# Merging the edge sort of a graph transformer into its embedding stage

**Trace summary.** The page is one execution under the profiler, slowest core; times in us unless marked ns, Lnnn a source line. Parts: engine busy times, 40 slices in busy tenths (PEclk is TensorE's granted clock), DMA queues, the critical chain, the costliest instruction groups (busy, mean ns, idle before and its releaser), DMA issues. The chain is left out here.

```text
span 2568.3 us, 33773 instructions
## 1 busy us (share of the span) xinstructions
PE 2266.1 (88%) x12706; PEld 2009.2 (78%) x12706; DVE 1584.8 (62%) x2594; ACT 999.8 (39%) x1550; POOL 254.1 (10%) x258
## 2 busy tenths in 40 slices
PE   6789999995996999952699999996989999989898
PEld 5679999995874778742588888874779999978697
DVE  7456566657867888752699999976733333335422
ACT  3113222325754544410588888862112222221120
POOL 0457760000000000002000000002100000000000
PEclk9999999998997999955799999997999999999899
DMA  3341111113431000076454554316411211134213
GB/s 111 104 155 39 40 41 44 66 46 124 134 120 58 1 9 9 23 249 248 148 212 174 184 188 173 139 50 221 150 50 38 68 43 38 54 113 140 103 55 136
DMA packets 105171, 263.09 MB, mean 102 GB/s; under 512 B 17663, under 2 KB 44662, under 8 KB 104606
## 3 DMA queue, kind: packets, MB, share of 16 engines
q1 hardware_dynamic: 94190, 239.92, 27.0%
q0 software_dynamic: 10816, 20.99, 2.9%
HBM read 295.69 MB, written 84.53 MB: 148 GB/s over the span
## 5 line engine op out<-in xcount | busy, mean ns | idle before, releaser
L2172 DVE TENSOR_TENSOR ex_wl<-ex_raw,ex_wh 128x1024 fp32r<-128x1024 f32 x324 | 375.7, 1219 | 60.0 <-ACT ex_wh L2239 59.1
L2239 ACT ACTIVATE ex_wh<-ex_raw 128x1024 fp32r<-128x1024 f32 x324 | 328.9, 1058 | 94.7 <-DMA ex_raw<-in_experts 59.9
L1464 DVE TENSOR_TENSOR m_kvf<-m_bank,m_bkv 128x256 f32<-128x256 f32 (+1 forms) x160 | 67.9, 425 | 222.5 <-PE m_bank L1369 209.7
L1130 POOL DMA_INDIRECT scratch_slots<-pay,idx x160 | 199.3, 1245 | 58.0 <-issue 58.0
L1369 PE MATMUL m_bank<-m_w_lo,xh 128*128 128x256 f32 (+1 forms) x1280 | 178.3, 281 | 0.0
L1369 PE MATMUL m_bank<-m_w_hi,xl 128*128 128x256 f32 (+1 forms) x1280 | 177.0, 280 | 0.0
L1369 PE MATMUL m_bank<-m_w_hi,xh 128*128 128x256 f32 (+1 forms) x1280 | 176.9, 281 | 0.0
L1630 PE MATMUL gl_bank<-gl_gh,gl_al 125*125 125x512 f32 x400 | 158.6, 397 | 8.0 <-DVE gl_al L1798 8.0
L1369 PEld LDWEIGHTS m_bank<-m_w_lo,xh 128*128 128x128 f32 (+1 forms) x1280 | 163.9, 186 | 0.1
L1369 PEld LDWEIGHTS m_bank<-m_w_hi,xl 128*128 128x128 f32 (+1 forms) x1280 | 162.3, 186 | 0.0
L1369 PEld LDWEIGHTS m_bank<-m_w_hi,xh 128*128 128x128 f32 (+1 forms) x1280 | 161.4, 186 | 0.0
(11 more groups left out here) (418 smaller groups left out, 5201.5 us busy)
## 6 DMA issues: line engine op xcount, KB each, us to landing
ex_raw<-in_experts SPq DMA_DIRECT2D x324, 512.0 KB
raw<-in_qkv SPq DMA_DIRECT2D x48, 512.0 KB, 6.8
xr<-scratch_res SPq DMA_DIRECT2D x45, 512.0 KB
scratch_res<-xr SPq DMA_DIRECT2D x36, 512.0 KB
ex_xr<-scratch_seats SPq DMA_DIRECT2D x27, 512.0 KB, 3.7
scratch_served<-ex_y SPq DMA_DIRECT2D x27, 512.0 KB, 2.6
scratch_at<-xr SPq DMA_DIRECT2D x48, 209.0 KB, 2.4
o_ar<-scratch_at SPq DMA_DIRECT2D x18, 512.0 KB, 5.1
```

Source lines behind the costliest of these rows:

```text
L1130: e.indirect_dma_start(dram["slot_rows"], bass.IndirectOffsetOnAxis(idx[:, k:k + 1].bitcast(U32), 0), pay[:, k, :], None).then_inc(scat.se ...
L1464: e.tensor_tensor(f, bank[KVB + s % 3][0:r, 0:W2], bkv[0:r], ALU.add)
L2172: return e.tensor_tensor(wl[:, n % RING], raw[:, unit[1]], wh[:, n % RING].bitcast(F32), ALU.subtract)
L2239: e.activation(wh[:, n % RING], raw[:, unit[1]], ACT.Copy).then_inc(high.sem)
```

**Timings so far.**

- time, median of 3 runs: 2573.24 us (2568.94 to 2573.39)
- profiled execution, its own time and span: 2570.46 us, 2568.3 us
- PE, DVE, ACT, POOL busy in the span: 88%, 62%, 39%, 10%
- scatters on GpSimd (160), busy and idle before them: 199.3 us, 58.0 us
- mean granted TensorE clock, share of full speed: 0.943
- first load of the embedding issued: 92.14 us
- last store of the embedding issued: 172.60 us
- first work of the stage after the attention: 603.57 us

**Task.**

```python
edge_index = jnp.stack([src, dst])                 # 2 x 20000, nodes 0..1249
xn = _layernorm(x, axis=-1)                        # 1250 x 1024
x1 = xn @ W1 + b1                                  # embedding, 1250 x 512
# four gated layers: degrees and messages by segment_sum over the edges
x = x + concat([x1, gnn_out]) + linear_attention(xn[None])[0]   # the "first attention"
x = x + moe(layernorm(x))
xn = _layernorm(x)
# W[row, col] += edge_weight, for all edges
x = x + (xn @ W.T + bias) + linear_attention_relu(xn[None])[0]
x = x + gated_mlp(layernorm(x))
```

**Modification.**

`graph_sort` and `embed` become one stage, `sort_and_embed`. The one-hots are laid bucket by bucket (102 buckets, of which 100 are used), in nine pieces of 12. For each group of three buckets TensorE multiplies by the triangular matrix with one row more, which gives the column counts too; ScalarE copies the result; VectorE multiplies it by the one-hot; TensorE adds the products up in PSUM by an identity. These steps are issued between the eight parts of the embedding's products in chunks 0 to 5. The counts go through DRAM to lie across the partitions. The transposed one-hots are held in a ring of four pieces of 16 columns, in rows of 125 contiguous edges, and the gathers run in chunks 6 to 8. The weights of the embedding are loaded within the stage; those of the attention once the last gather is done. The ring of input chunks is four deep instead of five. All 160 scatters run beside the attention.

```diff
 
-def embed(nc, tag, xh, xl, x_dram, w_dram, bias_dram, x1, res, beside, raw, first, then):
-    RING = 5
-    with Phase(nc, tag) as p:
+def sort_and_embed(nc, xh, xl, x_dram, w_dram, bias_dram, x1, res, dram, idx, pay, spill, raw, then, xa):
+    RING, PB, HR, LR, QC, TR, SHIFT = 4, 12, 3, 4, 16, 4, 17
+    NB = 102
+    NP = -(-NB // PB)
+    OVER = -(-2 ** SHIFT // TP)
+    GROUPS_AT, SUMS_AT = range(0, 5), range(1, 6)
+    TURN_AT = {4: range(0, 2), 5: range(2, 4), 6: range(4, 7), 7: range(7, 10)}
+    GATHER_AT = {6: range(0, 4), 7: range(4, 7), 8: range(7, 10)}
+    assert all(v * OVER >> SHIFT == v // TP for v in range(N)) and EP < P and EK < 256 and EP < 256 and EK % QC == 0
+    with Phase(nc, "em") as p:
...
+        PIECES, QS = range(NP), range(EK // QC)
+        wide = lambda i: min(PB, NB - i * PB)
+        groups = [(i, j) for i in PIECES for j in range(wide(i) // 3)]
+        last = lambda i: (i, wide(i) // 3 - 1)
...
+        first = Ahead(p, raw.rearrange("p s (h n) -> p (s h) n", n=NH), U, "first")
         w = Resident(p, KC, NH, first.raw, KC, first)
-        ahead, next_dram = Ahead(p, raw, [2, 0, 1]), then
...
+        hot = sb("hot", [EP, HR, PB, EK], BF16)
+        loc = sb("loc", [EP + 1, LR, PB, EK], BF16)
+        hot_t = lambda q: raw.bitcast(BF16)[0:NBUCK, q % TR, 0:QC * EP]
...
+        pg = p.ctx.enter_context(nc.psum_tensor("em_pg", [P, 1024], F32))
+        got = pg[0:EP, 0:4 * EK].rearrange("p (k f) -> p k f", f=4)
+        part = pg[0:EP, 512:512 + 3 * EK]
+        pn = pg[:, 1000:1004]
+        slot = lambda c: xa[:, c % RING] if c % RING < RING - 1 else xb
...
+            def load_hot(q):
+                if q >= TR:
+                    e.wait_ge(*gathered[q - TR])
+                e.dma_start(hot_t(q), dram["keys"][q:q + 1].broadcast_to([NBUCK, QC * EP])).then_inc(keys_in[q % TR].sem, 16)
+            e.dma_start(src[:], dram["src"]).then_inc(e_in.sem, 16)
+            e.dma_start(dst[:], dram["dst"]).then_inc(e_in.sem, 16)
+            e.dma_start(wgt[:], dram["edge_weight"]).then_inc(e_in.sem, 16)
+            load(0)
+            load(1)
+            for u in U:
+                first.load(e, w_dram, u)
+            load(2)
             e.dma_start(bias[:], bias_dram.broadcast_to([P, NH])).then_inc(ld.sem, 16)
-            for c in range(2, RING):
-                load(c)
-            e.wait_ge(*w.low[KC - 1])
-            for s in range(3):
-                ahead.load(e, next_dram, s)
+            load(3)
+            e.wait_ge(*key_turned["high"])
+            e.dma_start(dram["key_rows"][0:P], key_t[:, 0]).then_inc(keys_out.sem, 16)
+            e.dma_start(dram["key_rows"][P:EK], key_t[0:EK - P, 1]).then_inc(keys_out.sem, 16)
+            e.wait_ge(*sconsts["ones"])
+            e.dma_start(dram["slots"], empty[:]).then_inc(fill.sem, 16)
             for c in C:
                 r = rows_of(c)
+                if c == 1:
+                    e.wait_ge(*w.low[KC - 1])
+                    e.wait_ge(*keys_out["high"])
+                    for q in range(TR):
+                        load_hot(q)
+                for q in (q for q in TURN_AT.get(c, ()) if q >= TR):
+                    load_hot(q)
+                if c == 8:
+                    e.wait_ge(*offset["offset"])
+                    e.dma_start(dram["offs"], off[:]).then_inc(offs.sem, 16)
+                if c == 9:
+                    e.wait_ge(*gathered[QS[-1]])
+                    for s in range(3):
+                        ahead.load(e, then, s)
                 e.wait_ge(*evicted[c])
                 e.dma_start(x1[tokens(c)], x1s[0:r, c % 2]).then_inc(x1_out[c % 2].sem, 16)
                 e.wait_ge(*summed[c])
-                e.dma_start(res[tokens(c)], xr[0:r, c % RING]).then_inc(x_out[c % RING].sem, 16)
+                e.dma_start(res[tokens(c)], slot(c)[0:r]).then_inc(x_out[c % RING].sem, 16)
                 if c + RING < TC:
                     load(c + RING)
+                for i in (2 * c, 2 * c + 1):
+                    if i < NP:
+                        e.wait_ge(*local[last(i)])
+                        e.dma_start(dram["cnts"][i * PB:i * PB + wide(i)],
+                                    loc[EP:EP + 1, i % LR, 0:wide(i)]).then_inc(cnt_out[i % LR].sem, 16)
+                if c == GROUPS_AT[-1]:
+                    for i in range(NP - LR, NP):
+                        e.wait_ge(*cnt_out[i % LR][i])
+                    e.dma_start(cnt[:], dram["cnts"][0:NBUCK]).then_inc(cnt_in.sem, 16)
             for c in range(TC - RING, TC):
                 e.wait_ge(*x_out[c % RING][c])
...
-            beside(e, p)
...
+            def count(m):
+                i, j = groups[m]
+                if j == 0:
+                    e.wait_ge(*hot_done[i])
+                if m == 0:
+                    e.wait_ge(*key_turned["high"])
+                else:
+                    e.wait_ge(*local[groups[m - 1]])
+                e.matmul(pg[0:EP + 1, 0:3 * EK], tri[0:EP, 0:EP + 1], flat(hot[:, i % HR, 3 * j:3 * j + 3]),
+                         start=True, stop=True).then_inc(ranked.sem)
+            def add(m):
+                i, j = groups[m]
+                if j == 0:
+                    e.wait_ge(*picked[i])
+                a = e.matmul(part, eye[0:EP, 0:EP], flat(loc[0:EP, i % LR, 3 * j:3 * j + 3]),
+                             start=m == 0, stop=m == len(groups) - 1)
+                if (i, j) == last(i):
+                    a.then_inc(piece_summed.sem)
+            def gather(q):
+                e.wait_ge(*hot_turned[q])
+                for k in range(QC):
+                    m = e.matmul(got[:, q * QC + k], hot_t(q)[:, k * EP:(k + 1) * EP], gm[:, q * QC + k],
+                                 start=True, stop=True)
+                m.then_inc(gathered.sem)
...
                     m = times(e, [(py[b][0:r], slice(0, NH))], (xh[:, k, tokens(c)], xl[:, k, tokens(c)]),
                               (w.hi[:, k], w.lo[:, k]), k == 0, k == KC - 1)
-                m.then_inc(done.sem)
+                    if k == KC - 1:
+                        m.then_inc(done.sem)
+                    if c in GROUPS_AT and KC * c + k < len(groups):
+                        count(KC * c + k)
+                    if c in SUMS_AT and KC * (c - 1) + k < len(groups):
+                        add(KC * (c - 1) + k)
+                    if c == 6 and k == 0:
+                        e.wait_ge(*beyond["beyond"])
+                        e.matmul(pn[0:NBUCK, 0:1], tri[0:NBUCK, 0:NBUCK], nch[:], start=True, stop=True)
+                        e.matmul(pn[:, 1:2], ones[0:NBUCK], nch[:], start=True, stop=True).then_inc(spread.sem)
+                    if c == 6 and k == KC - 4:
+                        e.wait_ge(*based["based"])
+                    if c in GATHER_AT and k >= KC - 4 and k - KC + 4 < len(GATHER_AT[c]):
+                        gather(GATHER_AT[c][k - KC + 4])
+                    if c == 7 and k == 0:
+                        e.wait_ge(*shown["shown"])
+                        for t in range(2):
+                            f = e.matmul(pn[:, 2 + t:3 + t], ends[:, t * P:(t + 1) * P], ones[0:NBUCK, 0:1],
+                                         start=True, stop=True)
+                        f.then_inc(found.sem)
                 if c + 2 < TC:
                     turn(c + 2)
...
+            def take(m):
+                i, j = groups[m]
+                e.wait_ge(*ranked[i, j])
+                if j == 0 and i >= LR:
+                    e.wait_ge(*piece_summed[i - LR])
+                    e.wait_ge(*cnt_out[i % LR][i - LR])
+                e.activation(flat(loc[:, i % LR, 3 * j:3 * j + 3]), pg[0:EP + 1, 0:3 * EK], ACT.Copy).then_inc(local.sem)
...
+                if c in GROUPS_AT:
+                    for m in range(KC * c, min(KC * c + KC, len(groups))):
+                        take(m)
...
+            def make_hot(i):
+                if i >= HR:
+                    e.wait_ge(*picked[i - HR])
+                by4 = lambda t: t.rearrange("p b (k f) -> p b k f", f=4)
+                b = slice(i * PB, i * PB + wide(i))
+                e.tensor_tensor(by4(hot[:, i % HR, 0:wide(i)]), by4(keyb[:].unsqueeze(1).broadcast_to([EP, wide(i), EK])),
+                                iob[0:EP, b].unsqueeze(2).broadcast_to([EP, wide(i), EK // 4, 4]),
+                                ALU.is_equal).then_inc(hot_done.sem)
+            def pick(i):
+                e.wait_ge(*local[last(i)])
+                o = loc[0:EP, i % LR, 0:wide(i)]
+                e.tensor_tensor(o, o, hot[:, i % HR, 0:wide(i)], ALU.mult).then_inc(picked.sem)
+            def turn_hot(q):
+                e.wait_ge(*keys_in[q % TR][q])
+                e.tensor_scalar(hot_t(q), hot_t(q), bid[0:NBUCK, 0:1], None, ALU.is_equal).then_inc(hot_turned.sem)
...
             moments_of(0)
             moments_of(1)
             scale(0)
             scale(1)
-            for u in U:
+            w.make_low(e, 0)
+            w.make_low(e, 1)
```

(228 more changed lines are left out.)

248 lines of the change are left out of this document (28 added, 220 removed).

**Forecast.** VectorE was taken as the merged stage's bound. About 29 us of lead-in, chunks 0 to 4 to 88 us, another 54 us and about 5 us put the attention near 147 instead of 178 us: 2543 us, range 2528 to 2563 us.

**After the run.** The kernel now needs 1.0% less time.

The kernel after takes 2545.98 us (median of 4 runs, 2542.74 to 2547.36), against 2572.42 us before (median of 4 runs): a ratio of 0.9898, 95% interval 0.9881 to 0.9915. That is 26.4 us, or 1.0%, less; 2543 us was forecast, with a range of 2528 to 2563 us. The profiled execution took 2547.36 us, with a span of 2545.3 us.

What follows compares the result with a forecast made beforehand.

Steps and rivals of the forecast that it cites:

- The gathers, forecast to fall from 36.8 to 13 to 20 us: In the sort: 160 tiny products with strided weights take 36.8 us; contiguous weights were taken to need 13 to 20 us.
- The two do not hide each other: Sort beside embedding: the embedding has little room, VectorE busy 29.59 of 35 us and TensorE all of it.
- VectorE becomes the bound, about 62 + 45 = 107 us plus waits: Merged stage: VectorE's embedding work and the rest of the sort add up to about 107 us, plus waits.
- The 45 us for the rest of the sort: VectorE's sort work left without halving and reducing the ranks, some 45 us, moves beside the embedding.
- the ring of waits: Chunks 0 to 4: evict, scale, split, pick, then TensorE's add and eight count steps, some 13 us each.
- Chunks 0 to 4, forecast to end at 88 us: Merged stage: after about 29 us of lead-in, five chunks of some 13 us each were said to end at 88 us.
- 29 us until the chunk loop runs: Start of the merged stage: edges, keys, moments and weight splits, partly prefetched before, take about 29 us.
- the 13 us for a chunk: Each of chunks 0 to 4: the ring, with each count step held by a 0.6 us ScalarE copy, some 13 us.
- Chunks 5 to 9, forecast at 54 us: Merged stage: these chunks carry the sums, the offsets and the gathers with their key loads, another 54 us.
- The end of the stage: From the last chunk until the next stage, the attention, starts: about 5 us.
- The scatters, forecast to be free: The 40 scatters joining 120 in the attention cost nothing: they end near 400 us, the attention runs to 603 us.
- 14 us for the halving and reducing of the ranks: In the sort: VectorE's halving and reducing of the ranks is dropped, about 14 us.

**Why the prediction was right.**

**The main cause of the gain is the contiguous layout of the gathers' weights, not the merging of the two stages.** Three numbers show it. The kernel before with that layout alone takes 2551.4 us, 20.2 us less than its 2571.6 us; the whole change gives 26.4 us. The merged stage with strided weights put back (16 elements apart, where the kernel before had 40) takes 2575.4 us, 29.4 us more than with contiguous ones, and is no faster than the kernel before. And 16 of these gathers (the small products that bring the buckets' bases back to the edges) take 3.64 us with strided weights and 1.04 us with contiguous ones, both at full clock. With the layout already there, all else that the change does adds 5.5 us (2551.4 to 2546.0 us; the slowest of four runs of the one, 2547.4 us, lies below the fastest of the other, 2550.9 us).

**The gathers, forecast to fall from 36.8 to 13 to 20 us: right in the mechanism, and a little better than forecast.** They fell to 12.0 us in the merged stage and to 17.3 us when the layout was changed alone. The price was read from the column counts, products of nearly the same shape with contiguous weights, which took 17.7 us for 160. The Trainium skill (SBUF — State Buffer, Door 1: The DMA port swizzle, its note on cachelines) says that SBUF is read at full bandwidth only while consecutive accesses fall into the same 16 bytes, so that a stride of up to 8 bf16 elements is free. The traces agree as far as they go: strides of 40 and of 16 elements both cost, about 0.23 us for each gather; no run has a stride between 1 and 16.

**"The two do not hide each other": right in outcome.** Merged with strided gathers, the two stages last as long as they did one behind the other: the attention started at 180.38 us, against 177.76 us before.

**"VectorE becomes the bound, about 62 + 45 = 107 us plus waits": wrong, in the sum and in the mechanism.** The 62 us for the embedding hold: VectorE was busy for 59.5 us in that stage before. The 45 us for the rest of the sort do not come out of the trace before. These are its busy times in the sort and in the embedding (the third pair of numbers is VectorE's), and the halving and the reducing that fall away:

```profile
0.00:92.00 92.00, 64.97 (x356) 58.05 (x356) 48.41 (x80) 20.81 (x34) 2.65 (x11) 1.00 0.28 78
92.00:178.00 86.00, 66.87 (x320) 54.07 (x320) 59.52 (x128) 17.24 (x30) 50.33 (x46) 0.97 0.54 172
```

```profile
L1042 DVE TENSOR_REDUCE gs_rank<-gs_loc 125x40 f32<-125x2000 bf16 x4 | 8.9, 2236 | 0.3
...
L1040 DVE TENSOR_TENSOR gs_loc<-gs_loc 125x2000 bf16<-125x2000 bf16 x4 | 4.8, 1201 | 0.3
```

48.4 less 13.7 leaves 34.7 us, and with the embedding 94.2 us; in the first 154 us of the merged kernel VectorE was busy for 96.2 us. TensorE was busy for 110.5 us of them; neither was the bound all the time. What set the pace of chunks 1 to 5 was the ring of waits that the prediction walked through: bias addition, scaling, split and product on VectorE, then TensorE's addition in PSUM and its eight count steps. TensorE waited 15.3 us in five times for that product.

**Chunks 0 to 4, forecast to end at 88 us: they ended at 95.5 us, and the forecast holds a slip.** Its own terms, 29 us until the chunk loop runs and five chunks of 13 us, add up to 94 us, not 88. With 94 us the walk puts the start of the attention at 153 us, where 154.0 us were measured, and the kernel at about 2548 us, where 2546.0 us were measured. That this sum comes so close is partly luck: chunk 0 ended 6 us earlier than its terms say (35.75 us instead of 42 us), and chunks 1 to 4 took 59.8 us instead of 52 us (15.7, 14.6, 15.9 and 13.6 us).

**What the 13 us for a chunk left out is TensorE's clock behind the wait.** In chunk 3 TensorE waited 3.07 us for VectorE's product, and behind the wait the granted clock was 0.50 for 5.7 us. At full clock that work would have taken about 3 us less, which is an estimate, and the chunk of 15.9 us would have taken 13. With the additions issued four steps later, and the one-hots made at other places in VectorE's order, the five waits of 15.3 us fell to one of 2.2 us, three of chunks 1 to 4 took 10.2 to 11.6 us, and the kernel took 2534.1 us, 11.9 us less than as changed. In the profiled executions of the two, chunks 1 to 5 differ by 13.1 us: TensorE stands still 6.8 us less, all its waits taken together, and needs 6.3 us less for the same products, at a granted clock of 0.94 instead of 0.84. How much of the latter comes from the shorter waits is not shown: with the same waits, another profiled execution of these chunks had 0.90.

**Chunks 5 to 9, forecast at 54 us: 51.6 us measured.** The end of the stage took 6.9 us where 5 us were forecast. In sum the attention started at 154.0 us where 147 us were forecast, and 177.8 us before.

**The scatters, forecast to be free: right.** With the 40 scatters moved and nothing else changed, the kernel took 2571.1 us against 2571.6 us (ratio 1.0003, interval 0.9994 to 1.0013).

**What stays open.** The prediction booked 14 us for the halving and reducing of the ranks that VectorE no longer does. No run takes this part alone. It is within the 5.5 us that remain beside the layout, together with the dropped counts, the overlap, and what the ring of waits and the half clock take back.

**What to carry to other kernels.**

Before merging two stages to hide small products, look at what one of them costs beside the same kind of product elsewhere in the trace: a factor of two between nearly equal shapes pointed to the layout of the weights here, and laying them out in rows was a short change that brought most of the gain. When stages are merged, place each step on the in-order engine late enough that its input is ready: a wait of 3 us was paid in chunk after chunk, and TensorE's half clock behind it came on top. When such a wait is removed, expect the next one (here a reload of the input ring) to show. And add up the terms of a forecast once more before using the sum: here a slip of 6 us stood in it, nearly a quarter of the gain.

**What the runs showed of the hardware.**

- The rate of the strided gathers did not depend on TensorE's clock: 16 lasted 3.66 us at a granted clock of 0.50 and 3.64 us at 1.00. With contiguous weights it did: 1.81 us and 1.04 us.
- With contiguous weights in the unmerged sort, the gathers ran at 17.3 us for 160, about 0.11 us each, although the granted clock in their windows read 1.00; in the merged stage that rate was seen only at 0.50 (16 in 1.81 us), and 1.04 us at 1.00. The triangular products of that sort show the same: 0.66 us each with 500 columns, where those of 480 columns in the merged stage took 0.60 to 0.66 us at 0.50 and 0.37 us at 1.00. This speaks for a half clock in the unmerged sort that the record does not show, and then a part of what merging gains is that the gathers run at full clock; no run settles it.
- The same code can be granted a different clock in two executions: chunks 1 to 5 of the merged stage, with the same 15.3 us of waits, lasted 74.0 us at 0.84 and 69.6 us at 0.90.
